# Product reads on another engine, compact head norms, and the next rows' first norm beside the end of the attention

## The diff under test

The reads of the chunk products move from VectorE to ScalarE, one instruction for all three results; the triangle masks on them go (the inversion reads only the lower part, and the mask on queries is folded into a table of the scan). Squares of keys and queries move from GpSimd and VectorE to ScalarE. The head norms are summed into a layout of 128 instead of 512 columns, and spread by smaller matmuls. The first norm of the next rows is issued between the scan and the swap of heads, with a norm of four rows ahead of the loop and one more behind its last round; x and the residual are loaded at the start of the scan. The diff is cut to these parts; the removed forms of moved parts are those of the listing above.

```diff
-                    pool.wait_ge(tapped.sem, tapped.at(it, s, TAPS - 2))
-                    nc.gpsimd.tensor_tensor(unit(s, SQK), unit(s, KF), unit(s, KF), ALU.mult).then_inc(k_squared.sem, 1)
...
+            def hold_x(it, s):
+                act.wait_ge(x_turned.sem, x_turned.at(it, s))
+                nc.scalar.activation(halves(s, XT), both(s), ACT.Copy).then_inc(x_held.sem, 1)
+
+            def end_first_norm(it):
+                for s in range(NS):
+                    act.wait_ge(centred.sem, centred.at(it, s, 0))
+                    nc.scalar.activation(unit(s, SQ), unit(s, XC), ACT.Square).then_inc(squared.sem, 1)
+                for s in range(NS):
+                    act.wait_ge(var_done.sem, var_done.at(it, s, 0))
+                    nc.scalar.activation(unit(s, ROWS, QT), bank(s, 0)[:, 0:QT], ACT.Sqrt, bias=sc("ln_eps")).then_inc(std_done.sem, 1)
+                act.wait_ge(head_mod.sem, head_mod.at(it, 0))
+                for s in range(NS):
+                    act.wait_ge(normed.sem, normed.at(it, s, 0))
+                    for k in range(K2):
+                        last = nc.scalar.activation(h[s][:, k, 1:T + 1], halves(s, XC)[:, k], ACT.Identity,
+                                                    bias=mod_ahead[:, s, SA * K2 + k:SA * K2 + k + 1], scale=mod_ahead[:, s, CA * K2 + k:CA * K2 + k + 1])
+                    last.then_inc(h_done.sem, 1)
+
+            for s in range(NS):
+                hold_x(0, s)
+            end_first_norm(0)
...
+                    if m:
+                        for s in rows:
+                            act.wait_ge(tapped.sem, tapped.at(it, s, m * (TAPS - 1) - 1))
+                            if m == 1:
+                                nc.scalar.activation(unit(s, SQK), unit(s, KF), ACT.Square).then_inc(k_squared.sem, 1)
+                            else:
+                                nc.scalar.activation(unit(s, SQ), unit(s, QF), ACT.Square).then_inc(q_squared.sem, 1)
...
-                    nc.scalar.activation(unit(s, NORMS_H, T), bank(s, 0), ACT.Sqrt).then_inc(head_norm.sem, 1)
+                    nc.scalar.activation(unit(s, NORMS_H, QT), bank(s, 0)[:, 0:QT], ACT.Sqrt).then_inc(head_norm.sem, 1)
...
+                def read_products(s, n):
+                    o, g = divmod(n, K2)
+                    act.wait_ge(prods.sem, prods.at(it, s, n))
+                    if n == 0:
+                        act.wait_ge(v_turned.sem, v_turned.at(it, s))
+                    got = bank(s, n % 2)[:, 0:OC * 3 * C].rearrange("p (c m t) -> p c m t", c=OC, m=3)
+                    three = stream[s][:, LOW * UNIT:(KTOK + 1) * UNIT].rearrange("p (m n) -> p m n", m=3)[:, :, g * T + o * OC * C:g * T + (o + 1) * OC * C]
+                    nc.scalar.activation(three.rearrange("p m (c t) -> p c m t", c=OC), got, ACT.Copy).then_inc(prods_read.sem, 1)
+
+                for o in range(2):
+                    expand_odd_keys(0, o)
                 for s in rows:
                     for o in range(NO):
+                        for g in range(K2):
+                            read_products(s, o * K2 + g)
+                        if o + 2 < NO:
+                            expand_odd_keys(s, o + 2)
+                        elif s + 1 < NS:
+                            expand_odd_keys(s + 1, o + 2 - NO)
...
+                for s in rows:
+                    act.wait_ge(solve_back.sem, solve_back.at(it, s))
+                    act.dma_start(x_tok[s], x_tiles[(it + 1) % ROUNDS, s]).then_inc(x_loaded[s].sem, 16)
+                    act.wait_ge(x2_moved[s].sem, it * 32 + 16)
+                    act.dma_start(unit(s, X2), x2_tiles[it, s]).then_inc(x2_moved[s].sem, 16)
...
                 for s in rows:
+                    act.wait_ge(o_held[s // 2].sem, o_held[s // 2].at(it, NC))
+                    nc.scalar.activation(unit(s, O_SQ), unit(s, O_ALL), ACT.Square).then_inc(o_sq.sem, 1)
+                    hold_x(it + 1, s)
+                for s in rows:
+                    act.wait_ge(o_mean.sem, o_mean.at(it, s))
+                    nc.scalar.activation(unit(s, RMS, 2 * T // DH), unit(s, RMS, 2 * T // DH), ACT.Sqrt,
+                                         bias=sc("rms_eps"), scale=1.0 / DH).then_inc(o_std.sem, 1)
+                end_first_norm(it + 1)
...
+            def centre_x(it):
+                dve.wait_ge(x_turned.sem, x_turned.at(it, 0))
+                nc.vector.tensor_copy(mod_ahead[:, :, :], modall[:, it, :, 0:2 * K2]).then_inc(head_mod.sem, 1)
+                for s in range(NS):
+                    dve.wait_ge(mean_done.sem, mean_done.at(it, s, 0))
+                    nc.vector.tensor_tensor(halves(s, XC), halves(s, XT), over_halves(bank(s, 0)), ALU.subtract).then_inc(centred.sem, 1)
+
+            def scale_x(it):
+                for s in range(NS):
+                    dve.wait_ge(std_done.sem, std_done.at(it, s, 0))
+                    nc.vector.reciprocal(unit(s, ROWS, QT, QT), unit(s, ROWS, QT)).then_inc(rstd_done.sem, 1)
+                for s in range(NS):
+                    dve.wait_ge(rstd_spread.sem, rstd_spread.at(it, s, 0))
+                    nc.vector.tensor_tensor(halves(s, XC), halves(s, XC), over_halves(bank(s, 1)), ALU.mult).then_inc(normed.sem, 1)
+
+            centre_x(0)
+            scale_x(0)
...
                 for s in rows:
-                    dve.wait_ge(tapped.sem, tapped.at(it, s, 2 * (TAPS - 1) - 1))
-                    nc.vector.tensor_tensor(unit(s, SQ), unit(s, QF), unit(s, QF), ALU.mult).then_inc(q_squared.sem, 1)
...
-                    nc.vector.tensor_scalar_add(unit(s, NORMS_H, T), unit(s, NORMS_H, T), NORM_EPS).then_inc(head_plus.sem, 1)
+                    nc.vector.tensor_scalar_add(unit(s, NORMS_H, QT), unit(s, NORMS_H, QT), NORM_EPS).then_inc(head_plus.sem, 1)
                 for s in rows:
                     dve.wait_ge(head_plus.sem, head_plus.at(it, s))
-                    nc.vector.reciprocal(unit(s, NORMS_H, T, T), unit(s, NORMS_H, T)).then_inc(head_rnorm.sem, 1)
+                    nc.vector.reciprocal(unit(s, NORMS_H, QT, QT), unit(s, NORMS_H, QT)).then_inc(head_rnorm.sem, 1)
...
-                def read_products(s, n):
...
-                    got = bank(s, n % 2)[:, 0:OC * 3 * C].rearrange("p (c m t) -> p c m t", c=OC, m=3)
-                    nc.vector.tensor_tensor(by_chunk(s, LOW)[:, g, cs], got[:, :, 0], later.unsqueeze(1).broadcast_to([P, OC, C]), ALU.mult)
-                    nc.vector.tensor_tensor(by_chunk(s, QMASK)[:, g, cs], got[:, :, 1], upto.unsqueeze(1).broadcast_to([P, OC, C]), ALU.mult)
-                    nc.vector.tensor_copy(by_chunk(s, KTOK)[:, g, cs], got[:, :, 2]).then_inc(prods_read.sem, 1)
...
-                for s in range(NS + 1):
-                    if s:
-                        start_solve(s - 1)
-                    for n in range(NO * K2):
-                        if s < NS:
-                            read_products(s, n)
-                        if s:
-                            for j in range(2 * n, min(2 * n + 2, C - 1)):
-                                solve_column(s - 1, j)
-                    if s:
-                        end_solve(s - 1)
+                for s in rows:
+                    start_solve(s)
+                    for j in range(C - 1):
+                        solve_column(s, j)
+                    end_solve(s)
...
-                            last = nc.vector.tensor_tensor(slot_of(s, "products"), each_head(by_chunk(s, QMASK)[:, :, c], K2), own([P, K2]), ALU.mult)
+                            last = nc.vector.tensor_tensor(slot_of(s, "products"), each_head(by_chunk(s, QMASK)[:, :, c], K2),
+                                                           own_upto.unsqueeze(1).broadcast_to([P, K2, HQ, C]), ALU.mult)
...
+                for s in rows:
+                    dve.wait_ge(o_sq.sem, o_sq.at(it, s))
+                    nc.vector.tensor_reduce(unit(s, RMS, NH), unit(s, O_SQ).rearrange("p (n e) -> p n e", e=DH), AX_X, ALU.add).then_inc(o_mean.sem, 1)
+                centre_x(it + 1)
+                for s in rows:
+                    dve.wait_ge(o_std.sem, o_std.at(it, s))
+                    nc.vector.reciprocal(unit(s, RMS, NH, NH), unit(s, RMS, NH)).then_inc(o_rstd.sem, 1)
+                    dve.wait_ge(o_rstd.sem, o_rstd.at(it, s))
+                    o = unit(s, O_ALL).rearrange("p (n e) -> p n e", e=DH)
+                    nc.vector.tensor_tensor(o, o, unit(s, RMS, NH, NH).unsqueeze(2).broadcast_to([P, NH, DH]), ALU.mult).then_inc(o_norm.sem, 1)
+                scale_x(it + 1)
...
+            def first_norm(it):
+                for s in range(NS):
+                    pe.wait_ge(x_loaded[s].sem, it * 16 + 16)
+                    for k in range(K2):
+                        for t in range(TT):
+                            last = nc.tensor.transpose(bank(s, k)[:, t * P:(t + 1) * P], x_tok[s][:, t, k * P:(k + 1) * P], mat("ident"))
+                    last.then_inc(x_turned.sem, 1)
```

(131 more changed lines are left out.)

55 lines of the change are left out of this document (10 added, 45 removed).

## What the kernel has to compute

```python
h = _layernorm(x, axis=-1) * (1 + ca) + sa          # of the first layer
x = x + ga * _L0_attn_ref(h, ...)
...
k = short_conv(x @ Wk.T + bk, conv_k)               # second layer; q and v alike
k = k / (jnp.linalg.norm(k, axis=-1, keepdims=True) + 1e-06)   # per head
b = eta[..., None] * k
# per chunk, one after the other
T = jnp.tril(Bi @ KiT, k=-1)
inv = jnp.linalg.inv(eyeC + T)
Ui = inv @ (Vi - Bi @ W_t)
W_new = W_t + KiT @ Ui
O_i = Qi @ W_avg * a + Qi @ W_t * c + T_mat * (Qi @ KiT) @ Ui
...
o = o * rsqrt(mean(o * o) + 1e-06) * rms_w          # per head
return o.reshape(B, L, Dm) @ Wout.T + bout
```

## Where the time went without the edit

| | before |
|---|---|
| median of 3 runs | 3316.67 us (3313.2 to 3319.67) |
| profiled execution | 3313.66 us, span 3311.8 us |
| TensorE busy | 2589.6 us, 78% |
| VectorE busy | 1925.2 us, 58% |
| ScalarE busy | 1312.4 us, 40% |
| GpSimd busy | 1283.7 us, 39% |
| products and inversions of a round, 919 to 1021.5 us | 102.5 us, granted clock 0.63 |
| scan of that round, 1021.5 to 1173 us | 151.5 us, granted clock 0.64 |

### One profiled run, no edit

How to read it: one execution, slowest core, us unless ns; L and a number is a source line. 1 busy time by engine, 2 the same in 40 slices (tenths; PEclk the granted TensorE clock), 3 DMA queues, 4 the chain that set the end, 5 groups by cost and what they waited for, 6 DMA issues and landing times.

```text
span 3311.8 us, 133483 instructions
## 1 busy us (share of the span) xinstructions
PE 2589.6 (78%) x57720; PEld 1825.1 (55%) x57721; DVE 1925.2 (58%) x4288; ACT 1312.4 (40%) x3099; POOL 1283.7 (39%) x1797
## 2 busy tenths in 40 slices
PE   5897578798757879875787987578786099988887
PEld 4442578554347854434785543468554088864554
DVE  2459865435886543688654368875466066643332
ACT  2336145433714533371354336135333044433332
POOL 0338334023833402373340237424112777135541
PEclk9998566899856679986668998666788599999999
DMA  8500000200000020000002000000321399743432
GB/s 299 198 26 0 4 1 0 77 1 26 0 3 1 0 77 1 26 0 3 1 0 77 1 26 0 3 1 0 139 73 72 121 325 327 257 148 104 122 115 62
DMA packets 148687, 225.50 MB, mean 68 GB/s; under 512 B 11440, under 2 KB 124400, under 8 KB 147952
## 3 DMA queue, kind: packets, MB, share of 16 engines
q1 hardware_dynamic: 72432, 96.82, 9.0%
q10 hardware_dynamic: 57600, 75.51, 6.4%
q0 software_dynamic: 18432, 50.36, 4.6%
HBM read 109.39 MB, written 113.25 MB: 67 GB/s over the span
## 4 chain that ended last, share of the span: by engine, by line
PE 63%; DVE 16%; issue 10%; POOL 6%; ACT 3%; DMA 1%; SPq 1%; ACTq 0%; DVEq 0%; POOLq 0%
PE ps L1521 58%; DVE mem L1297 3%; DVE mem L1300 2%; POOL xin_slots_q L813 2%; PE ps L1810 2%; POOL mem L748 1%; PE ps L1861 1%; PE ps L1876 1%; POOL mem L752 1%; DVE mem L1307 1%; DVE mem L1278 1%; DVE mem L1268 1%; DVE mem_c L1508 1%; DVE mem L1312 1%; PE ps L1586 1%
## 5 line engine op out<-in xcount | busy, mean ns | idle before, releaser
L1521 PE MATMUL ps<-mem 32*32 32x32 f32 (+4 forms) x50656 | 1360.9, 233 | 330.1 <-issue 108.0
L1521 PEld LDWEIGHTS ps<-mem 32*32 32x32 f32 (+1 forms) x50656 | 969.2, 141 | 714.1 <-issue 649.0
L1521 PE MATMUL ps<-mem_c 128*128 128x128 f32 (+4 forms) x2152 | 505.4, 375 | 30.2 <-POOL mem_c L806 14.3
L1521 PE MATMUL ps<-mem,mats 128*32 128x128 f32 (+3 forms) x2240 | 395.3, 368 | 143.2 <-DVE mem L1246 72.4
L786 POOL TENSOR_TENSOR mem<-mem,tabs 128x64 f32<-128x64 f32 x1024 | 268.7, 293 | 408.6 <-PE ps L1521 317.4
L1521 PEld LDWEIGHTS ps<-mem,mats 128*128 128x128 f32 (+1 forms) x2240 | 275.8, 177 | 265.3 <-DVE mem L1246 86.5
L967 ACT ACTIVATE mem<-mem,tabs 128x64 f32<-128x64 f32 x1024 | 291.6, 340 | 279.4 <-PE ps L1521 239.4
L1521 PEld LDWEIGHTS ps<-mem_c 128*128 128x128 f32 (+2 forms) x2152 | 303.1, 193 | 152.9 <-issue 134.5
L1057 ACT ACTIVATE mem_c<-ps,mem_c 64x128 f32<-64x128 f32 x240 | 87.4, 364 | 229.1 <-PE ps L1521 206.0
L739 POOL TENSOR_TENSOR mem<-mem 128x1024 f32<-128x1024 f32 x16 | 126.6, 7939 | 96.2 <-DVE mem L1224 96.2
L1810 PE MATMUL ps<-mats,mem_c 128*128 128x128 f32 x480 | 91.7, 274 | 90.7 <-DMA mem_c<-xin_slots_q 89.8
(11 more groups left out here) (166 smaller groups left out, 3624.2 us busy)
## 6 DMA issues: line engine op xcount, KB each, us to landing
x_rows<-mem ACTq DMA_DIRECT2D x32, 512.0 KB, 3.1
mem_c<-x_rows SPq DMA_DIRECT2D x32, 512.0 KB, 4.6
mem<-in_x ACTq DMA_DIRECT2D x20, 512.0 KB, 6.1
xin_slots_q<-mats SPq DMA_DIRECT2D x5, 2048.0 KB, 7.5
xin_slots_k<-mats SPq DMA_DIRECT2D x5, 2048.0 KB, 7.5
xin_slots_v<-mats SPq DMA_DIRECT2D x5, 2048.0 KB, 7.5
mem_c<-xin_slots_q SPq DMA_DIRECT2D x20, 512.0 KB, 4.5
yout_slots_q<-mem_c ACTq DMA_DIRECT2D x20, 512.0 KB, 6.0
```

The source lines that it names most:

```text
L1521: return nc.tensor.matmul(dst, lhsT, rhs, start=start, stop=stop)
```

## Expected

VectorE was taken to bound the product reads and inversions, busy 92.2 of 102.5 us. Sum: 3316 less 104 (inversions), less 4 (head norms), plus 8 (moved norm): 3216 us, 3170 to 3265 eight times in ten.

## Timing with the edit

Faster: a run takes 1.6% less time than it did.

The changed kernel takes 3263.38 us (median of 4 runs, 3256.56 to 3271.9) against 3316.13 us (median of 4, 3313.2 to 3319.67): a ratio of 0.9841 with a 95% interval of 0.9825 to 0.9857, or 52.8 us less. The profiled execution of it spans 3262.1 us, that of the kernel before 3311.8 us.

The account below looks back on a forecast made before the run.

Parts of the forecast that it names:

- the two terms on the inversions: First loop, four rounds: shorter inversions without the reads and an earlier first inversion, together about 26 us a round, 104 in all.
- The reads leave the inversions: Four inversions on VectorE: about 20 us of reads leave the 91 us a round, so an inversion takes about 17.7 us.
- The prediction's way to a slower kernel: GpSimd's traffic holds an inversion at 23 us and the norm behind the scan runs 12 us longer: about 3336 us; slower 0.04.
- The first inversion starts 6 us earlier: Start of the inversions: first-row products no longer queue behind VectorE, so the first inversion starts some 6 us earlier each round.
- Head norms bring 0 to 3 us a round: Head norms: key squares leave GpSimd and norms shrink, but value additions wait for ScalarE's taps after eight squares; 0 to 3 us gained.
- The norm beside the output loses some 8 us: Next rows' norm, moved between scan and head swaps: about 8 us lost in all.
- three gains of 3 us and one loss of 19: Next rows' norm: the sum behind its net loss, put at about 8 us; the last round does a norm nobody reads.
- The scan was to keep its length: Scan after the inversions: untouched but for its start.

## Afterwards

### Why the prediction was right in direction and about twice too large in size

The main cause of the measured gain is that VectorE, which sets the pace of the inversions, no longer reads the chunk products: with that part alone the kernel took 3275.04 us against 3315.91 of the kernel before in the same runs, 41 of the 53 us. A second part is the stage ahead of it, from the last convolution tap to the turned values, 25.3 us over the loop. The forecast was 3216 us, 100 us less than before; 53 came, at 3263.38, inside the range of 3170 to 3265 but only just. That it came inside is luck: the two terms on the inversions fell short of the forecast by 67 us, and the stage ahead brought 21 more than was forecast. With the squares put back, and that gain gone, the kernel took 3284.47 us, outside the range.

- The reads leave the inversions. The direction was right, and VectorE did set the end. The term was mis-sized: the forecast took the busy time of the reads, 20 us a round, off the 91 us of the four inversions, which leaves 71, or 17.7 each. They took 25.2, 19.8, 17.5 and 17.5, or 79.9, so 11.1 us came off. Busy time overstated what the reads cost: three of them between two columns, 0.28 us each, pushed the next column back by only 0.48 us, since each started 0.2 us behind the one ahead and the first while a column still ran. At 21 such groups of 0.48 us and three more of 0.3 that is 11.0 us. The columns themselves cost the same, 51.9 us before and 51.8 after.
- GpSimd beside the inversions. The prediction's way to a slower kernel was that GpSimd's traffic would hold an inversion at 23 us. It does hold the first two of the round, whose columns of 128x156 took up to 1.89 and 2.36 us beside such an instruction and 0.32 without. But it did so before the change as well, so it does not explain what was missed. It is a gain still to be had: with most of that work taken away from there the four inversions took 71.9 us and the kernel 3237.29. That this is near the forecast's 71 is chance. The Trainium skill, in "SBUF — State Buffer", section "Who interferes with whom", states that a VectorE instruction with two SBUF inputs and a GpSimd instruction that reads SBUF exclude each other for a whole instruction. By that rule these columns wait until GpSimd's instruction is done, and the trace agrees: the column of 1.89 us ends 0.2 us behind the zeroing that began before it, and transposes, which have one input, took 1.98 us beside it and 1.90 alone.
- The first inversion starts 6 us earlier. This step failed. From the turned values to the first inversion it took 17.9 us in the second round, 16.4 before. The forecast put the wait on VectorE's queue; but after the change VectorE stands idle for 12.98 us ahead of the inversion, and ScalarE's 32 reads of a round wait 37.1 us for TensorE. The first row's products on TensorE, with the gaps between them, set it: from their first instruction to the inversion it took 13.9 us, 14.5 before, and they began 4.0 us behind the turned values, 1.9 before. This is 30 us of the forecast's 100 (6 expected and 1.5 lost, four times).
- Head norms bring 0 to 3 us a round. They brought 6.3, so the term was mis-sized. The forecast held the value additions on GpSimd to ScalarE's eight squares. The four squares of keys fitted into idle time of ScalarE; the four of queries, 3.88 us, did come ahead of its scaled taps. Even so the additions began 4.3 us behind the last tap, where they had begun 11.8 us behind it, as GpSimd's key squares came first. Neither part does it alone: with the squares alone on ScalarE the kernel took 3321.55 us, since VectorE's wide norms then end last, and with the compact norms but the squares put back it took 3284.47, since GpSimd does.
- The norm beside the output loses some 8 us. Its own figures, three gains of 3 us and one loss of 19, add up to 10. The stages show 17.6 us more behind the scan in each of four rounds and 21.2 less at the head of three, a loss of 6.9 over the loop. With the norm put back the kernel took 3258.85 us, 4.5 less, and the intervals overlap: no gain is seen, and a loss of this size is too small for the runs to separate.
- The scan was to keep its length: 608.2 us over the loop before, 606.0 after.

### What to carry to other kernels

When work leaves the engine that sets the pace, do not take its busy time off: look in the timeline at how far each instruction pushes back the next one on the path, from start to start, as short instructions can overlap. A second thing to look for there is instructions of one shape with two durations, and what another engine does in the long ones; compare them before and after the change, since a cost that stands in both explains no difference. Before forecasting that a stage starts earlier, find the engine that feeds it and add up its instructions; here TensorE needed nearly 14 us for the first row's products whoever read them. Where two engines each take about the same time through a stage, relieving one alone shows nothing, so test the parts together as well as apart.

### What was not expected of the hardware

A VectorE instruction can be as long as GpSimd's beside it, whatever its own size. The addition of epsilon shrank from 128x512 to 128x128 and hardly from its 2.45 us, beside GpSimd's additions of 2.3 us each. VectorE and GpSimd of the changed kernel in the second round, in their timelines:

```profile
866.98 9.28 DVE L1303 TENSOR_SCALAR mem<-mem 128x128 f32<-128x128 f32 x4
876.18 3.37 DVE L1306 RECIPROCAL mem<-mem 128x128 f32<-128x128 f32 x4
```

```profile
859.91 18.57 POOL L753 TENSOR_TENSOR mem<-mem 128x1024 f32<-128x1024 f32 x8 [1.64 <-ACT mem L931]
```

Four additions of epsilon take 9.28 us, and each ends 0.08 to 0.09 us behind one of GpSimd's; the four reciprocals of the same size right behind them, beside GpSimd's next work, take 3.37. No run takes GpSimd away from here, so that it holds the additions is read from these ends alone.

It also goes the other way. The four key squares on GpSimd before the change have a mean of 7940 ns, but no square took that long (first the least, the median and the most of one, in ns; then VectorE in the second round):

```profile
L739 POOL TENSOR_TENSOR mem<-mem x16: 1887/1890/26092, 259.5 to 2040.2; 128x1024 f32<-128x1024 f32 x16
```

```profile
837.66 25.26 DVE L1224 SCALAR_TENSOR_TENSOR mem<-mem,scal 128x512 f32<-128x512 f32 x38
862.83 4.62 DVE L1230 TENSOR_TENSOR mem<-mem 128x1024 f32<-128x1024 f32 x4
```

In each round the first square took 26.09 us, in the second from 843.12 to 869.21, and the other three 1.89 each. VectorE's taps and squares ran on without a gap until 867.45, and the first square ended 1.76 us behind them: about the time of one square. So it looks as if GpSimd waited out the whole row of VectorE's instructions; no run tests it.
